# Order of put and gather on GpSimd in the expert tiles of a two-layer mixture-of-experts block

## What was changed

In the loop over a layer's slots, GpSimd issues the put of tile s-2 first and the gather of tile s+4 second. Both waits stay as they are, as do the buffers and the other engines' programs.

```diff
             for s in range(SLOTS):
+                if s >= 2:
+                    put(s - 2)
                 if s + RING < SLOTS:
                     gather(s + RING)
-                if s >= 2:
-                    put(s - 2)
             put(SLOTS - 2)
             put(SLOTS - 1)
```

## The computation

```python
def _L0_ffn_ref(x, w_router, w_fc, w_proj):      # 8 experts, top 2
    top_vals, top_idx = jax.lax.top_k(x_flat @ w_router, 2)
    probs = softmax(top_vals)
    h = einsum('nc,ecd->ned', x_flat, w_fc)
    y = einsum('ned,edc->nec', square(relu(h)), w_proj)
    out = einsum('nec,ne->nc', y, w_tok)         # w_tok: probs at top_idx

def _L1_ffn_ref(x, gate_w, w1, w3, w2):          # 16 experts, top 2
    ...
    for e in range(16):
        y = (silu(x @ w1[e]) * (x @ w3[e])) @ w2[e]
        out = out + combine[:, e:e + 1] * y
```

## The kernel as it stood

| what | value |
|---|---|
| median of 3 runs | 1547.89 us (1546.54 to 1548.91) |
| the profiled execution's own time | 1549.57 us |
| its span | 1547.8 us |
| granted TensorE clock, mean | 0.919 |
| TensorE busy | 1264.3 us, 82% |
| VectorE busy | 1047.6 us, 68% |
| ScalarE busy | 881.5 us, 57% |
| GpSimd busy | 559.7 us, 36% |
| software DMA queue (the indirect transfers) | 25.18 MB, 5.4% of 16 engines |

### Its profile

The page is one execution under the profiler, slowest core; times in us unless marked ns, Lnnn a source line. Parts: engine busy times, 40 slices in busy tenths (PEclk is TensorE's granted clock), DMA queues, the critical chain, the costliest instruction groups (busy, mean ns, idle before and its releaser), DMA issues. The chain is left out here.

```text
span 1547.8 us, 28755 instructions
## 1 busy us (share of the span) xinstructions
PE 1264.3 (82%) x8658; PEld 1106.9 (72%) x8659; DVE 1047.6 (68%) x2721; ACT 881.5 (57%) x2306; POOL 559.7 (36%) x814
## 2 busy tenths in 40 slices
PE   4799999999999999999646883778888887418993
PEld 3798989999998989898525772656666666207882
DVE  6576767767676767767565446578888885595444
ACT  5455655555555656556424553577877874435551
POOL 4122222323131332312015770264454452055772
PEclk9899999999999999999757996979999999658996
DMA  4000000000000000000133333855455400722336
GB/s 133 1 22 1 21 1 21 0 20 0 0 20 0 20 0 20 0 1 1 44 119 100 103 101 112 215 77 70 59 65 60 54 0 1 239 57 68 102 102 201
DMA packets 73275, 86.39 MB, mean 56 GB/s; under 512 B 6992, under 2 KB 65792, under 8 KB 73216
## 3 DMA queue, kind: packets, MB, share of 16 engines
q1 hardware_dynamic: 64000, 60.49, 17.3%
q0 software_dynamic: 9216, 25.18, 5.4%
HBM read 61.52 MB, written 24.12 MB: 55 GB/s over the span
## 5 line engine op out<-in xcount | busy, mean ns | idle before, releaser
L462 POOL TENSOR_TENSOR l0a_probs<-l0a_probs,a_inverse 128x128 f32<-128x128 f32 x64 | 25.6, 400 | 513.8 <-DVE a_inverse L769 513.8
L671 ACT ACTIVATE l0a_probs<-a_score,a_shift 128x128 f32<-128x128 f32 (+3 forms) x256 | 134.0, 526 | 69.6 <-DVE a_shift L764 63.4
L1819 ACT ACTIVATE a_probs<-a_score,a_shift 128x128 f32<-128x128 f32 (+3 forms) x256 | 134.3, 534 | 26.5 <-DVE a_shift L1891 25.4
L1908 DVE TENSOR_TENSOR a_pT_lo<-a_turn,a_pT_hi 128x384 fp32r<-128x384 f32 (+1 forms) x192 | 113.9, 595 | 47.3 <-ACT a_pT_hi L1830 47.3
L759 DVE CUSTOM_DVE_ANT_0 a_score<-a_score,l0c_causal_row 128x128 f32<-128x128 f32 (+3 forms) x256 | 123.3, 502 | 4.6 <-PE a_score L52 2.1
L777 DVE TENSOR_TENSOR a_pT_lo<-a_turn,a_pT_hi 128x384 fp32r<-128x384 f32 (+1 forms) x192 | 114.8, 598 | 13.8 <-ACT a_pT_hi L681 12.4
L681 ACT CAST a_pT_hi<-a_turn 128x384 fp32r<-128x384 f32 (+1 forms) x192 | 97.2, 511 | 43.6 <-PE a_turn L552 42.8
L1830 ACT CAST a_pT_hi<-a_turn 128x384 fp32r<-128x384 f32 (+1 forms) x192 | 93.4, 529 | 38.6 <-PE a_turn L1735 38.6
L1891 DVE TENSOR_REDUCE a_shift<-a_score 128x1 f32<-128x128 f32 (+3 forms) x256 | 111.7, 478 | 4.3 <-PE a_score L1727 4.3
L1735 PE MATMUL a_turn<-all_ident,a_probs 128*128 128x128 f32 x640 | 105.5, 282 | 5.8 <-POOL a_probs L1701 5.0
L1701 POOL TENSOR_SCALAR a_probs<-a_probs,a_inverse 128x256 f32<-128x256 f32 (+2 forms) x192 | 109.6, 587 | 0.0
(11 more groups left out here) (381 smaller groups left out, 4552.0 us busy)
## 6 DMA issues: line engine op xcount, KB each, us to landing
l_qs<-qk_parts SPq DMA_DIRECT2D x56, 128.0 KB, 4.8
l_ks<-qk_parts SPq DMA_DIRECT2D x56, 128.0 KB, 8.6
qk_parts<-p_parts SPq DMA_DIRECT2D x16, 384.0 KB, 3.5
l1f_up_lo<-in_L_ffn_w_dram SPq DMA_DIRECT2D x4, 1408.0 KB, 11.8
token_rows<-ln_xn SPq DMA_DIRECT2D x8, 512.0 KB, 2.9
l1f_up_lo<-choice_outs SPq DMA_DIRECT2D x8, 512.0 KB, 7.4
all_x<-in_L_attn_x_dram SPq DMA_DIRECT2D x4, 512.0 KB, 5.5
l0a_w_raw<-in_L_attn_Wk_dram SPq DMA_DIRECT2D x8, 256.0 KB, 2.7
```

Of the source, the lines that this page charges most:

```text
L671: last = act.activation(probs[u % 2][:, TRI[i]:TRI[i] + (i + 1) * P], score_bank[bank][:, col:col + (i + 1) * P], ACT.Exp, bias=shift[:, u ...
L1819: last = act.activation(probs[u % 4][:, TRI[i]:TRI[i] + (i + 1) * P], score_bank[bank][:, col:col + (i + 1) * P], ACT.Exp, bias=shift[:, u ...
L1908: dve.tensor_tensor(pT[v % 2][1][:, at:at + width], turn_bank[group][:, 0:width], f32(pT[v % 2][0][:, at:at + width]), ALU.subtract).then_ ...
```

## Expected

The prediction took GpSimd's stream of issues to bound both expert stages. About 5.0 us for the later last gathers plus 0.7 us for layer 1's long steps gave 1553.6 us, between 1550.8 and 1557.5.

## Measured

The kernel needs nearly the same time, 0.46% more.

The kernel became slower. Its median is 1555.3 us over 5 runs (1552.22 to 1555.83) against 1546.54 us over 5 runs of the kernel before (1545.62 to 1548.91). The ratio is 1.0046 with a 95% interval of 1.003 to 1.0062, which is 7.1 us (4.6 to 9.6) of 1546.54. The two medians alone are 8.8 us apart; the text goes by the ratio and its interval.

What follows compares the result with a forecast made beforehand.

Steps and rivals of the forecast that it cites:

- second term: In layer 1, a gather now waits for the eviction of tile s-2; long steps may cost 0 to 3 us, taken as 0.7.
- GpSimd bounds both expert stages: From first put to last gather in both layers, issues follow every 1.285 us with no wait left.
- Two more issues ahead of the last gather cost 2.57 us a layer: In each layer, 34 puts and 33 gathers instead of 33 and 32 precede the last gather, starting it 2.57 us later.
- The delay reaches the end: The last gather's delay lies on the path: about 2.46 us at layer 1's last tile, the full 2.57 in layer 0.
- The coupling of eviction, put, gather and transpose: In layer 1, a round of three tiles takes 7.8 us against GpSimd's 7.71; 0 to 3 us possible, 0.7 taken.
- The way to no slowdown: TensorE's pace sets layer 1, so only layer 0 pays: 1550.5 us, within 0.2%; chance of within 0.2%: 0.14.

## Afterwards

### Why the prediction was right, and where its second term was too small

The kernel lost 7.1 us (4.6 to 9.6). The main cause is that in each layer two more issues of 1.285 us stand on GpSimd ahead of the last gather, 2.57 us a layer and 5.1 in all. Waits of GpSimd for ScalarE in layer 1 added 2.4 us.

**GpSimd bounds both expert stages. Right.** The claim was that from a layer's first put to its last gather the indirect DMAs follow each other every 1.285 us with nothing to wait for. When the second multiplication of layer 1 was cut to one product of three, TensorE's matmuls fell from 512 to 373 in 80 us, and the time from first put to last gather stayed at 104.08 us against 104.11. TensorE had been busy for 79.47 of those 80 us and GpSimd for 61.10, so the larger busy share did not name the bound. The page's 36% for GpSimd over the span hides this, since the stages are a small part of it, and its busy time leaves out the 0.30 us between two issues. The Trainium skill, page "Perfetto Trace Analysis", section "DMA Instruction — SWDGE (GPSIMD)", says that the profiled end of such an instruction is the end of writing its descriptors, not the end of the transfer. The traces agree: an issue is 0.97 us long, and a gather's rows could be transposed 3.11 to 3.20 us after its start.

**Two more issues ahead of the last gather cost 2.57 us a layer. Right, and this is the main cause.** The prediction counted one issue because the gather of tile 6 no longer fills the idle time before the first put, and one because a put that used to follow the last gather now precedes it. Layer 0 went from 83.53 to 86.30 us, with no wait in the stretch; 2.57 us of that are the two issues and 0.2 a pace of 1.288 instead of 1.285 us in that execution. Half the change at a time gave 84.83 us when only the later slots were reordered and 84.80 us when only the earlier ones were, one issue each. With TensorE's steps made shorter in layer 1, the two orders differed there by 2.64 us.

**The delay reaches the end. Right.** From the last gather to the last put it took 9.89 us before and 9.96 after in layer 0, and 11.30 and 11.20 in layer 1. In two kernels that had the old order there it took 12.05 and 11.87 us, so these figures are good to some tenths. One put fewer stands behind the last gather, and that gives nothing back: those puts wait for the last tiles to pass through TensorE and ScalarE anyway.

**The coupling of eviction, put, gather and transpose costs 0.7 us. Mechanism right, size too small.** The prediction put the round of three tiles at 7.8 us against GpSimd's 7.71 and allowed layer 1 up to 3 us, of which it took 0.7. The trace after the change shows nine puts of layer 1 that wait for ScalarE's eviction, 2.42 us in all; reordering half the slots gave 0.69 and 0.81 us. What was mis-sized is TensorE's step in that round: the prediction used one step of 2.65 us, and the steps are not equal. In the chain of waits after the change a tile's transposes start like this:

```profile
1487.31 0.44 PE l1me_x L1313 x2
...
1490.15 0.41 PE l1me_x L1313 x2
...
1492.93 0.37 PE l1me_x L1313 x2
...
1495.38 0.37 PE l1me_x L1313 x2
...
1497.82 0.38 PE l1me_x L1313 x2
```

From one tile's transposes to the next the steps are 2.84, 2.78, 2.45 and 2.44 us. This is one round with a long step, from the timelines of GpSimd, TensorE and ScalarE after the change: a put, the gather behind it, the transposes of that gather's rows, the eviction at the end of that step, and the put that waited for it.

```profile
1433.29 0.99 POOL L1263 DMA_INDIRECT choice_outs<-l1me_outs,l1f_put_at  x1 [0.31 <-issue]
1434.58 0.97 POOL L932 DMA_INDIRECT l1f_rows<-token_rows,l1f_gather_at  x1 [0.30 <-issue]
1437.63 0.41 PE L1313 MATMUL l1me_x<-all_ident,l1f_rows 128*128 128x128 f32 x2
1440.51 0.37 ACT L1373 COPY l1me_outs<-l1me_down 128x256 f32<-128x256 f32 x1 [0.53 <-PE l1me_down L52]
1441.17 0.99 POOL L1263 DMA_INDIRECT choice_outs<-l1me_outs,l1f_put_at  x1 [0.46 <-ACT l1me_outs L1373]
```

Its parts are 1.29, 3.05, 2.88 and 0.66 us, together 7.88, which is 0.17 over GpSimd's 7.71 for three tiles; the put waited 0.16. In the round of the tile ahead of this one the gather's part is 2.77 us and the step's 2.74, and its put does not wait. So one put in four waits, by 0.16 to 0.24 us each time. GpSimd is the bound, so a wait is not made up in the short steps: eight of them make 1.6 us.

The long steps are not TensorE's work alone. In the kernel before, rows lay ready from 1407 to 1458 us and every step took 2.44 to 2.47 us. From the transposes to the eviction it was 2.55 to 2.65 us there; later, when TensorE had begun to wait for rows, it was 2.88 us in every fourth tile, as after the change:

```profile
1438.89 0.44 PE L1313 MATMUL l1me_x<-all_ident,l1f_rows 128*128 128x128 f32 x2
...
1441.54 0.37 ACT L1373 COPY l1me_outs<-l1me_down 128x256 f32<-128x256 f32 x1 [0.54 <-PE l1me_down L52]
...
1468.64 0.41 PE L1313 MATMUL l1me_x<-all_ident,l1f_rows 128*128 128x128 f32 x2
...
1471.52 0.37 ACT L1373 COPY l1me_outs<-l1me_down 128x256 f32<-128x256 f32 x1 [0.53 <-PE l1me_down L52]
```

The old order had about 3 us between such an eviction and its put, so GpSimd did not feel it. Why it is one tile in four stays open.

The remaining 0.83 us is the first wait. It followed a late transfer, for which the prediction had no term: the rows of a gather that started at 1412.96 were transposed 3.75 us later.

```profile
1416.71 0.44 PE L1313 MATMUL l1me_x<-all_ident,l1f_rows 128*128 128x128 f32 x2 [0.94 <-DMA l1f_rows<-token_rows,l1f_gather_at]
```

With TensorE's work in layer 1 cut to fewer products the new order waited 0.07 us in all.

**The way to no slowdown, by which TensorE's pace sets layer 1 and only layer 0 pays, did not happen.** Layer 1 lost 5.04 us from first to last put, more than layer 0. In the kernel before, a tile whose rows lay ready took TensorE 2.44 to 2.47 us and GpSimd's two issues 2.57, so TensorE slowly caught up with the gathers. In all it waited only 1.7 us for rows in five places, but it was waiting by the end of the layer, and gathers that start 2.57 us later relative to the first put bring that point forward.

**The sum.** The forecast was 5.0 + 0.7 = 5.7 us, from 1547.89 to 1553.6. The stages lost 2.84 + 5.04 = 7.9 us, and the times give 7.1 us (4.6 to 9.6), so the median of 1555.3 us was above the forecast by 1.7 us. What the waits add beyond 0.7 us is 1.7 us too. That the two figures are equal is luck: the median of before was 1.35 us lower in the larger set of five runs, which makes the step from median to median 8.8 us and not the 7.4 of issues and waits.

### What to carry to other kernels

When one engine issues all transfers of a pipeline back to back, find the transfer that the end hangs on and count the instructions ahead of it: here each one cost 1.285 us, at either end of the loop, and the change of order removed none. A load that can be issued in the idle time before the first store should stay there, and the last load should be as early in the stream as its buffer allows. A load queued behind a store also takes over the store's wait, and for a bound engine it was the longest steps of its partner here, not the mean, that decided what this costs.

### What the runs showed of the hardware

An indirect DMA of 128 rows of 1 KB keeps GpSimd for 0.97 to 1.00 us and is followed by 0.30 us before the next can start, whether it gathers or puts. In eight profiles one such pair of issue and gap took 1.285 to 1.288 us. By the median a put landed in 2.4 us and a gather in 2.7 or 2.8. The Trainium skill, page "DMA: Bandwidth & Descriptors", section "Anatomy of one DMA — SWDGE (gpsimd) path", gives 2.0 us plus the bytes over 436 GB/s for one DMA of this path; for 128 KB that makes an estimate of 2.3 us, close to the 2.4 and below the 2.7 measured for a gather.

A late transfer can cost more than its delay. In the profiled execution of the kernel with the new order in layer 1 only, the rows of the last tile but one were transposed 4.4 us after their gather's start instead of 3.1 or 3.2, and TensorE stood idle for 1.51 us. Its granted clock then fell from 1.00 (2.4 GHz) to 0.50 (1.2 GHz). The chain of waits of that execution, and then its busy times in stretches of 2 us (length, then PE, PEld, DVE, ACT, POOL busy, clock, DMA share, GB/s):

```profile
1511.82 4.38 DMA l1f_rows<-token_rows,l1f_gather_at
1516.25 0.44 PE l1me_x L1316 x2
```

```profile
1513.00:1515.00 2.00, 1.74 (x12) 1.38 (x10) 1.12 (x3) 0.85 (x4) 1.60 (x2) 1.00 0.45 133
1515.00:1517.00 2.00, 0.75 (x4) 0.56 (x5) 0.00 (x0) 0.43 (x2) 1.34 (x2) 1.00 0.24 72
1517.00:1519.00 2.00, 2.00 (x12) 1.74 (x10) 0.97 (x3) 0.79 (x3) 0.00 (x0) 0.67 0.19 66
1519.00:1521.00 2.00, 2.00 (x8) 1.78 (x9) 0.23 (x2) 0.75 (x2) 0.38 (x1) 0.50 0.00 0
```

The steps of the last tiles took longer, and last gather to last put took 17.09 us instead of 11.20. Such a fall with tiles still to do was seen once in eight profiles, and the idle time alone does not explain it. The same execution had a gap of the same length at the start of layer 1, after rows that came 4.46 us behind their gather, and there the clock stayed at 1.00:

```profile
1415.52 0.44 PE L1316 MATMUL l1me_x<-all_ident,l1f_rows 128*128 128x128 f32 x2 [1.56 <-DMA l1f_rows<-token_rows,l1f_gather_at]
```

```profile
1415.00:1417.00 2.00, 1.48 (x10) 1.41 (x11) 0.42 (x1) 0.37 (x1) 1.70 (x2) 1.00 0.42 131
1417.00:1419.00 2.00, 2.00 (x14) 1.56 (x13) 0.74 (x3) 1.33 (x4) 0.34 (x2) 1.00 0.24 70
```

Late rows are not peculiar to the new order. In two kernels that had the old order at the end of layer 1, the last tile but one was transposed 3.99 and 3.80 us after its gather's start. TensorE stood idle for 1.11 and 0.81 us, the clock stayed at 1.00, and last gather to last put took 12.05 and 11.87 us.

The read-back after the last put, which no kernel here changed, also varied: from the last put to the end of the span it took 24.6 us before the change and 26.0 after. The wait for those loads ended the chain with 5.02 us of DMA in one execution and 8.69 us in the other. The cause of that is open.
